# Swapped operands in the attention values, film in two halves, and key tiles projected in halves placed by hand

**Trace summary.** The page is one execution under the profiler, slowest core; times in us unless marked ns, Lnnn a source line. Parts: engine busy times, 40 slices in busy tenths (PEclk is TensorE's granted clock), DMA queues, the critical chain, the costliest instruction groups (busy, mean ns, idle before and its releaser), DMA issues.

```text
span 260.5 us, 5274 instructions
## 1 busy us (share of the span) xinstructions
PE 232.2 (89%) x2100; PEld 142.5 (55%) x2100; DVE 169.2 (65%) x419; ACT 153.2 (59%) x260; POOL 45.3 (17%) x72
## 2 busy tenths in 40 slices
PE   7799979399999988999889999999999998888875
PEld 2333325399754434367587666666666666542335
DVE  4598997999933254633764878778787780144571
ACT  6669986966825974825376556665566656500140
POOL 8885994000000010000310000000000000000120
PEclk9999999779999999999999999999999999968997
DMA  5999102000909000004999999979999896600000
GB/s 128 227 321 431 75 0 84 0 0 10 356 0 357 8 0 0 0 3 62 99 138 104 125 100 129 115 103 118 98 112 107 101 114 200 292 3 0 1 1 5
DMA packets 5663, 26.88 MB, mean 103 GB/s; under 512 B 2083, under 2 KB 2628, under 8 KB 3942
## 3 DMA queue, kind: packets, MB, share of 16 engines
q1 hardware_dynamic: 5638, 26.54, 52.9%
HBM read 16.84 MB, written 0.03 MB: 65 GB/s over the span
## 4 chain that ended last, share of the span: by engine, by line
PE 60%; DVE 17%; ACT 10%; POOL 4%; DMA 4%; issue 3%; POOLq 1%; SPq 0%; DVEq 0%
PE B L1116 32%; PE A L1116 22%; DVE mid L759 4%; ACT probs L657 4%; DMA ctxT<-in_ctxT 4%; ACT probs L567 1%; DVE top L768 1%; POOL ctxT L380 1%; DVE mid L775 1%; PE B L1344 1%; DVE probs L846 1%; POOL rstd L377 1%; PE B L1459 1%; PE A L1161 1%; PE A L1224 1%
## 5 line engine op out<-in xcount | busy, mean ns | idle before, releaser
L1000 DVE TENSOR_REDUCE mx<-B 128x1 f32<-128x512 f32 (+1 forms) x104 | 65.0, 656 | 17.6 <-PE B L1116 17.0
L657 ACT ACTIVATE probs<-A 128x896 f32<-128x896 f32 x56 | 50.6, 917 | 26.7 <-PE A L1116 26.4
L377 POOL TENSOR_TENSOR rstd<-ve,mhalf 64x1 f32<-64x1 f32 x9 | 5.2, 574 | 188.7 <-DVE ve L694 181.9
L1116 PE MATMUL B<-probs,scores 128*32 128x128 f32 x736 | 34.0, 280 | 2.5 <-ACT probs L657 2.5
L1116 PE MATMUL B<-scores,moe_w 128*128 128x512 bf16 (+1 forms) x96 | 26.0, 354 | 0.4 <-DVE mx L1000 0.4
L1116 PE MATMUL A<-ctxT,qq 97*128 97x512 f32 (+1 forms) x52 | 22.8, 582 | 2.3 <-DMA ctxT<-in_ctxT 1.6
L1116 PEld LDWEIGHTS B<-probs,scores 128*32 128x32 f32 x736 | 19.0, 109 | 10.0 <-ACT probs L657 5.8
L759 DVE MAX8 mid<-scores 128x8 f32<-128x196 f32 x64 | 17.7, 348 | 3.0 <-ACT scores L492 3.0
L1116 PEld LDWEIGHTS A<-ctxT,qq 97*128 97x128 f32 x52 | 9.3, 189 | 16.1 <-issue 7.4
L846 DVE SCALAR_TENSOR_TENSOR probs<-scores,top,probs 128x512 f32<-128x512 f32 (+1 forms) x26 | 17.5, 716 | 0.1
L492 ACT ACTIVATE scores<-A 128x512 f32<-128x512 f32 (+1 forms) x26 | 13.9, 576 | 5.2 <-PE A L1116 5.0
(11 more groups left out here) (374 smaller groups left out, 372.0 us busy)
## 6 DMA issues: line engine op xcount, KB each, us to landing
ctxT<-scores SPq DMA_DIRECT2D x20, 148.0 KB, 4.7
ctxn<-in_ctxn SPq DMA_DIRECT2D x1, 2352.0 KB, 19.3
moe_w<-in_moe_w SPq DMA_DIRECT2D x1, 2304.0 KB, 8.5
ctxn<-in_moe_w SPq DMA_DIRECT2D x1, 2304.0 KB, 9.2
scores<-in_e_gu SPq DMA_DIRECT2D x1, 2048.0 KB, 8.7
ctxn<-scores SPq DMA_DIRECT2D x10, 148.0 KB, 4.6
moe_w<-scores SPq DMA_DIRECT2D x10, 148.0 KB, 4.8
blob_m<-in_blob_m SPq DMA_DIRECT2D x1, 1467.0 KB, 14.4
```

The source lines that it names most:

```text
L377: nc.gpsimd.tensor_tensor(rstd[:, :], ve[:, :], mhalf[0:T, :], ALU.pow).then_inc(S["rstd_ready"], 1)
L657: A_(probs[:, (n % RING) * 1024:(n % RING) * 1024 + w], A[:, 2 * (n % 2):2 * (n % 2) + 2, :].rearrange("p a b -> p (a b)")[:, 0:w], ACT.Ex ...
L1000: V.tensor_reduce(mx[:, m, t:t + 1], bank[:, 0:SB0[t][1]], AX_X, ALU.max).then_inc(S["max_used"], 1)
L1116: return mm(out_, lhsT, rhs, start=start, stop=stop)
```

**Starting point.**

- median of 3 runs: 260.38 us (260.24 to 261.11)
- the profiled execution, whole: 262.31 us
- its span, first to last instruction: 260.5 us
- PE busy: 232.2 us, 89% of the span, 2100 products
- DVE busy: 169.2 us, 65%
- ACT busy: 153.2 us, 59%
- mean granted clock of PE: 0.967 of full

**Task.**

```python
# layer 1 (x: 64x128, ctx: 6272x96)
attn = scatter(softmax(top_k(Q @ K.T, 32)))          # 4 heads, 6272 columns
c_t  = attn.mean(heads) @ (ctx @ Wv)
u    = layernorm(x) * (1 + g*scale_in) + g*shift_in   # scale_in, shift_in  = c_t @ W_film_in  + b
y    = s4d(u)                                         # convolution over the tokens, through a spectrum
y    = y * (1 + g*scale_out) + g*shift_out            # scale_out, shift_out = c_t @ W_film_out + b
xt   = x + y
xt   = xt + gelu(layernorm(xt) @ W1 + b1) @ W2 + b2   # the MLP
x    = x + layernorm(xt)
# layer 2: gated low-rank block with a running sum, layer 3: mixture of 8 experts, top 2, and a shared one
# layer 4: 16 heads over the whole context
k    = ctx @ Wk + bk                                  # 6272 keys, independent of all the above
```

**Change tried.** The operands of `values` change places: `attnT` is stationary (128 columns), the context streams (96 columns), and the sum comes out as `c2`, 128 by 96; the copy, the transpose and the semaphores of `c2T` go. The film is two products of 256 columns, in the banks A2 and B1, each with its own signal, its bias rows move from group 10 to group 2, and DVE copies the output's scale to `f2` early, so that `y1` is one instruction. A key tile from 3 to 11 is projected in two products of 256 columns. The table of places goes for these tiles; every half, every subtraction and every copy is written out at its place. The first half of tile 3 stands in group 11 of the attention; the copy of the spectrum `kf` on ACT moves ahead of the last three `evac_attn`. The spins of this stage go, and the fill `weights` ahead of the groups has 18 products of ones, not 6.

```diff
-FILL = {"x0": 9, "x0T": 1, "q0": 1, "qq0": 2, "flag": 6, "weights": 6, "n3": 2, "acc": 3, "n4T": 1, "v2": 3, "s2": 5, "pT": 2, "o2": 1, "y2": 8, "u6T": 1}
-SPIN = {"c2T": 2, "c2": 2, "cT": 1, "hT": 2, "ut": 3, "g1": 2, "vT": 2, "turn": 1, "down": 1, "x3": 3}
+FILL = {"x0": 9, "x0T": 1, "q0": 1, "qq0": 2, "flag": 6, "weights": 18, "n3": 2, "acc": 3, "n4T": 1, "v2": 3, "s2": 5, "pT": 2, "o2": 1, "y2": 8, "u6T": 1}
+SPIN = {"turn": 1, "down": 1, "x3": 3}
...
-FILM_AT = 10
+FILM_AT = 2
 K_EARLY = 3
-K_AT = {"early": (0, 4), "flag": (4, 5), "film": (3, 5), "xf": (5, 6), "y": (6, 8), "up": (8, 9), "mlp": (9, 11), "moe": (11, 12), "vT": (12, 13),
-        "route": (13, 14), "up1": (14, 15)}
+K_AT = {"early": (0, 4), "flag": (4, 5)}
...
-        c2T = sb("c2T", [DC, P]); c2 = sb("c2", [P, DC])
+        c2 = sb("c2", [P, DC]); f2 = sb("f2", [T, D])
...
+        film = [A[0:T, 2, 0:2 * D], B[1][0:T, 0:2 * D]]
...
+            act.wait_ge(S["kf_ps"], 2)
+            A_(kf[:, :, :], A[0:FREQ, 3, 2 * D:4 * D].rearrange("p (c d) -> p c d", c=2), ACT.Copy).then_inc(S["kf_sb"], 1)
             for b in range(len(GROUPS) - EVAC_LAG, len(GROUPS)):
                 evac_attn(b)
-            act.wait_ge(S["kf_ps"], 2)
-            A_(kf[:, :, :], A[0:FREQ, 3, 2 * D:4 * D].rearrange("p (c d) -> p c d", c=2), ACT.Copy).then_inc(S["kf_sb"], 1)
 
             def evac_values(b):
...
-            for place in ("film", "xf", "y"):
-                keys_at(place)
+            key_hi(3)
+            key_mid(3)
+            key_hi(4)
+            key_low(3)
+            key_mid(4)
+            key_hi(5)
+            key_low(4)
+            key_mid(5)
+            key_hi(6)
+            key_hi(7)
 
             act.wait_ge(S["pre0_ready"], 1)
             A_(hid0[:, :], pre0[:, :], ACT.Gelu).then_inc(S["gelu0_ready"], 1)
-            for place in ("up", "mlp"):
-                keys_at(place)
+            key_low(5)
+            key_mid(6)
+            key_hi(8)
+            key_mid(7)
+            key_hi(9)
+            key_low(6)
+            key_mid(8)
+            key_low(7)
+            key_hi(10)
 
             act.wait_ge(S["g2_pre"], 1)
             A_(ge2[:, :], gpre[:, :], ACT.Exp, scale=-1.0).then_inc(S["g2_exp"], 1)
-            keys_at("moe")
-            keys_at("vT")
+            key_mid(9)
+            key_low(8)
+            key_hi(11)
+            key_mid(10)
+            key_low(9)
+            key_hi(12)
+            key_low(10)
 
             act.wait_ge(S["route_pre"], 1)
             A_(rex[:, :], rpre[:, :], ACT.Exp, scale=-1.0).then_inc(S["route_exp"], 1)
-            keys_at("route")
+            key_mid(11)
+            key_mid(12)
 
...
             moe_raw(0)
-            keys_at("up1")
+            key_low(11)
+            key_low(12)
...
-            dve.wait_ge(S["c2T_ps"], 1)
-            V.tensor_copy(c2T[:, :], B[0][0:DC, 0:P]).then_inc(S["c2T_sb"], 1)
             dve.wait_ge(S["c2_ps"], 1)
-            V.tensor_copy(c2[:, :], B[1][:, 0:DC]).then_inc(S["c2_sb"], 1)
+            V.tensor_copy(c2[:, :], B[0][:, 0:DC]).then_inc(S["c2_sb"], 1)
             dve.wait_ge(S["cT_ps"], 1)
             V.tensor_scalar(cT[:, :], B[0][0:DC, P:P + T], W["gate"][0:DC, :], None, ALU.mult).then_inc(S["cT_sb"], 1)
 
             dve.wait_ge(S["film_ps"], 1)
-            link(V.tensor_tensor(xm[:, :], xin[:, :], B[3][0:T, 0:D], ALU.mult))
-            V.tensor_tensor(xm2[:, :], xm[:, :], B[3][0:T, D:2 * D], ALU.add).then_inc(S["xm_ready"], 1)
-            link(V.tensor_tensor(sh[:, :], x0[:, :], B[3][0:T, 3 * D:4 * D], ALU.add))
+            link(V.tensor_tensor(xm[:, :], xin[:, :], film[0][:, 0:D], ALU.mult))
+            V.tensor_tensor(xm2[:, :], xm[:, :], film[0][:, D:2 * D], ALU.add).then_inc(S["xm_ready"], 1)
+            dve.wait_ge(S["film_ps"], 2)
+            V.tensor_copy(f2[:, :], film[1][:, 0:D])
+            link(V.tensor_tensor(sh[:, :], x0[:, :], film[1][:, D:2 * D], ALU.add))
...
-            link(V.tensor_copy(y1[:, :], B[1][0:T, 0:D]))
-            link(V.tensor_tensor(y1[:, :], y1[:, :], B[3][0:T, 2 * D:3 * D], ALU.mult))
+            link(V.tensor_tensor(y1[:, :], B[1][0:T, 0:D], f2[:, :], ALU.mult))
...
-            def key_raw(n):
+            def key_raw(n, half=None):
                 if n >= K_EARLY + 4:
                     pe.wait_ge(S["k_low"], n - 3)
                 if n == 3:
                     pe.wait_ge(S["kf_sb"], 2)
                 s, w = SB0[n]
-                one(key_bank(n), W["wk1"], ctxT[:, s:s + w]).then_inc(S["k_ps"], 1)
+                a, b = (0, w) if half is None else (half * BANK // 2, (half + 1) * BANK // 2)
+                ins = one(key_bank(n)[:, a:b], W["wk1"], ctxT[:, s + a:s + b], start=(a == 0), stop=(b == w))
+                if b == w:
+                    ins.then_inc(S["k_ps"], 1)
...
+            def minus_hi(n):
+                key_minus(n, 0, "k_hi", "k_rest")
+
+            def minus_mid(n):
+                key_minus(n, 1, "k_mid", "k_left")
...
                 pe.wait_ge(S["attnT_sb"], b + 1)
                 for i, c in enumerate(GROUPS[b]):
-                    last = one(B[0][0:DC, 0:P], ctxn[:, c * DC:(c + 1) * DC], attnT[:, b % 3, i * P:(i + 1) * P],
+                    last = one(B[0][:, 0:DC], attnT[:, b % 3, i * P:(i + 1) * P], ctxn[:, c * DC:(c + 1) * DC],
...
+                if b == len(GROUPS) - 2:
+                    key_raw(3, 0)
...
                     pe.wait_ge(S["film_row"], 2)
-                    one(B[3][0:T, :], one_at["film_b"][:, 0:T], W["film_1"], stop=False)
+                    pe.wait_ge(S["wcf_sb"], 1)
+                    for i in range(2):
+                        one(film[i], one_at["film_b"][:, 0:T], W["film_1"][:, 2 * i * D:2 * (i + 1) * D], stop=False)
...
-            values(len(GROUPS) - 1).then_inc(S["c2T_ps"], 1)
+            values(len(GROUPS) - 1).then_inc(S["c2_ps"], 1)
             pe.wait_ge(S["flag_ps"], 1)
             pe.wait_ge(S["topk_final"], 1)
-            spin("c2T", B[1])
-            pe.wait_ge(S["c2T_sb"], 1)
-            nc.tensor.transpose(B[1][:, 0:DC], c2T[:, :], W["ident"][0:DC, 0:DC]).then_inc(S["c2_ps"], 1)
-            spin("c2", B[0])
+            key_raw(3, 1)
             pe.wait_ge(S["c2_sb"], 1)
             pe.wait_ge(S["sel0_ready"], 1)
             one(B[0][0:DC, P:P + T], c2[:, :], seln[:, :]).then_inc(S["cT_ps"], 1)
...
-            spin("cT", B[1])
+            key_raw(4, 0)
             pe.wait_ge(S["cT_sb"], 1)
             pe.wait_ge(S["wcf_sb"], 1)
-            one(B[3][0:T, :], cT[:, :], wcf[:, :], start=False).then_inc(S["film_ps"], 1)
-            project_keys("film")
-            keep_clock_up("film")
+            for i in range(2):
+                one(film[i], cT[:, :], wcf[:, 2 * i * D:2 * (i + 1) * D], start=False).then_inc(S["film_ps"], 1)
+            minus_hi(3)
+            key_raw(4, 1)
             pe.wait_ge(S["xm_ready"], 1)
             for c in range(2):
                 last = one(B[2][0:FREQ, c * D:(c + 1) * D], W["dft_x"][:, c * FREQ:(c + 1) * FREQ], xm2[:, :])
             last.then_inc(S["xf_ps"], 1)
-            project_keys("xf")
-            keep_clock_up("xf")
+            key_raw(5, 0)
+            minus_mid(3)
+            minus_hi(4)
             pe.wait_ge(S["prod_ready"], 1)
             yo = B[1][0:T, 0:D]
             one(yo, W["idft"][:, 0:T], pa[:, 0, :], stop=False)
             one(yo, W["idft"][:, T:2 * T], pb[:, 1, :], start=False, stop=False)
             one(yo, W["idft"][:, 2 * T:], pb[:, 0, :], start=False, stop=False)
             one(yo, W["idft"][:, 2 * T:], pa[:, 1, :], start=False).then_inc(S["y_ps"], 1)
-            project_keys("y")
-            keep_clock_up("y")
+            key_raw(5, 1)
+            minus_mid(4)
+            key_raw(6, 0)
+            key_raw(6, 1)
+            minus_hi(5)
+            key_raw(7, 0)
             pe.wait_ge(S["norm_ready"], 2)
             nc.tensor.transpose(B[2][:, 0:T], hn[:, :], idT).then_inc(S["tokT_ps"], 1)
-            spin("hT", B[0])
+            key_raw(7, 1)
             pe.wait_ge(S["tokT_sb"], 2)
             for c in range(4):
                 last = one(B[3][:, c * T:(c + 1) * T], W["w1"][:, c * P:(c + 1) * P], hT[:, :])
             last.then_inc(S["up0_ps"], 1)
-            project_keys("up")
-            keep_clock_up("up")
             one(B[2][0:T, 0:D], one_at["b2"][:, 0:T], W["b2"], stop=False)
+            minus_mid(5)
+            minus_hi(6)
+            key_raw(8, 0)
             pe.wait_ge(S["gelu0_ready"], 1)
             for c in range(4):
                 last = one(B[2][0:T, 0:D], hid0[:, c * T:(c + 1) * T], W["w2"][:, c * D:(c + 1) * D],
                            start=False, stop=(c == 3))
             last.then_inc(S["mlp0_ps"], 1)
-            project_keys("mlp")
-            keep_clock_up("mlp")
+            key_raw(8, 1)
+            minus_hi(7)
+            key_raw(9, 0)
+            key_raw(9, 1)
+            minus_mid(6)
+            minus_hi(8)
```

(47 more changed lines are left out.)

**Outcome.** The kernel now needs 0.99% less time.

Thirteen executions of each kernel on one chip: before 260.61 us median (259.80 to 262.52), changed 259.30 us (257.10 to 263.75); the ratio is 0.9901, 95% interval [0.9871, 0.9930]. By the ratio the change is faster by about 2.6 us; the forecast was 4.45. The ratio leaves out three executions of the changed kernel that took over 1.5% longer than its fastest, 261.86, 263.25 and 263.75 us; with them the medians differ by 1.3 us only. Executions of the changed kernel scatter much more than those of the old one, and the profiled one is that of 263.25 us, with a span of 261.5. That this profile is slower than the one of before, 262.31, is itself the most useful thing in it.

A forecast was written before the change was run, and what follows sets the result against it. DVE was taken to bound the group loop, then one thread of short steps that PE meets with key work, plus a clock fall. Terms sum to 4.45 us against the 260.38 median: 255.9 us, range 253.9 to 258.7.

The forecast's parts named there:

- tail of the loop: film row, swap, copy and transpose: End of the group loop: moved bias row gains 0.5, swap loses 0.15, removed copy and transpose gain 0.69; 1.05 us.
- film halves and forward transform: Behind the loop: `xm` needs only the first film half, 0.5; less PE work before the forward transform, 0.8 us.
- backward transform: Behind the spectrum's products: PE has less key work ahead of the backward transform; gain 0.5 us.
- `y1` and the transpose of `hn`: After the backward transform: one copy and its link go, 0.3; less PE work before `hn`'s transpose, 0.5 us.
- Gelu and `W2`: Gelu's table load waits behind `key_hi(7)`, loss 0.3; PE is free about when Gelu ends, gain 0.65 us.
- `W2` to `ut`: From the `W2` product to `ut`: PE's work just fits; 0, with up to 0.6 us of loss, one copy.
- router: Before the router's product: a row and two subtractions nearly covered by `vT`'s two copies; gain 0.75 of 0.83 us.
- router to experts; `c2` copy to film: Stretches between other terms, counted as 0; the experts' start keeps its copies of tiles 11 and 12.
- clock in the loop: Group loop: a fall a little later is no less likely than none; backlog reaches the tail, loss 0.3 us.
- the rival's held steps: Film to router: PE's subtractions and halves wait for ACT copies, 3 us return; gain 1.45, 258.9 us; chance 0.22.
- The forecast's own bounds: Bounds on transform, Gelu, `ut` and loop terms around the forecast, said to make 254.8 to 257.4 us.
- The rival on the other side: Clock falls in the stage or loop tail: one 6.8 us fall loses 3.4, a second gives 262.7; chance 0.05.

The follow-up runs named there:

- the filled kernel: The run groups_filled: the changed kernel with products of ones inside groups 0 and 1; 256.37 us, ratio 0.9790.
- `unswap_filled`: Changed kernel with products of ones in groups 0 and 1, and the old operands of the values with copy and transpose of `c2T`; 258.10 us, 0.9871.
- `groups_filled`: Changed kernel plus products of ones that nothing reads, 6 in group 0 and 3 in group 1; 256.37 us, ratio 0.9790.
- `filmboth_filled`: Changed kernel with products of ones in groups 0 and 1, and DVE waiting for both film halves before `xm`; 257.36 us, ratio 0.9830.
- `whole_filled`: Changed kernel with products of ones in groups 0 and 1, each key tile one 512-column product at its second half's place; 259.28 us, ratio 0.9890.
- `fill6`: Changed kernel with 6 products of ones ahead of the groups, as before, not 18; 259.56 us, ratio 0.9884.
- `unswap_again`: Second run of the changed kernel, groups not filled, with the old operands of the values and the `c2T` copy and transpose; 258.80 us, ratio 0.9874.

**Why the prediction was right, and where it was not.**

The sign was right and most of the stage. The ratio puts the changed kernel at 257.8 on the forecast's base of 260.38, inside the range, and that is in part luck: the forecast had the clock wrong, and the median of all thirteen executions, 259.30, lies above the range. The terms, the last column from the profile of the filled kernel against that of before:

| term | predicted | measured |
|---|---|---|
| tail of the loop: film row, swap, copy and transpose | 1.05 | 1.11 |
| film halves and forward transform | 1.3 | 1.38 |
| backward transform | 0.5 | 0.43 |
| `y1` and the transpose of `hn` | 0.8 | 0.84 |
| Gelu and `W2` | 0.35 | 0.14 |
| `W2` to `ut` | 0 | -0.18 |
| router | 0.75 | 0.34 |
| router to experts; `c2` copy to film | 0 | 0.16 |
| clock in the loop | -0.3 | +0.3, or down to -4.3 |

*Tail.* The loop of the filled kernel is 1.43 us shorter than that of before, 0.32 of it from the clock (31.26 to 30.94 in the old kernel with the new fill). The copy and the transpose were 0.76, 0.69 in the sum; the swap's loss of 0.15 was none, and the rest, 0.35 in place of 0.5, is the moved row. Eight swapped passes take 1.03 us (the filled kernel's row at 51.02), 1.04 with the old operands. The row with only 64 moving columns, which I had taken as the nearest, spoke of another operand shape. The Trainium skill (TensorE: Matmul & The Clock Gate, section LDWEIGHTS) says that a weight load's time goes with its columns, and the traces agree in the direction: a load of `values` lasts 163 ns on average with 96 columns (`unswap_filled`) and 192 with 128 (`groups_filled`). The passes themselves last 275 ns on average in both.

*Film and forward transform.* The sum of the two terms was right, its split wrong: the early half is worth 0 (`filmboth_filled`), since PE, not DVE, decides when the transform starts. The text had said so, and still counted 0.5 for the film. The whole 1.38 comes of what PE does there, 0.43 of it of the halves (`whole_filled`).

*Gelu.* The table load starts 90.66 - 89.11 = 1.55 us behind the transpose, 1.0 before; `key_hi(7)` stands ahead of it as foreseen, but loses 0.55 and not 0.3: the half tile ahead of it takes 0.70 us and not 0.5. *`ut`.* PE waits 0.53 us at 96.40 for ACT's copy of tile 6's last part, the step named as the tightest; 0.18 of it reaches `ut`. *Router.* The gap shrank by 0.53; `vT` came 0.19 later behind `ut`. PE waits for no copy there: the two subtractions ahead of the router's product are still running when `vT` is ready. So of the rival's held steps, 3 us, only the 0.18 at `ut` came; the rest of the 0.8 us that the stage lacks here, at Gelu and the router, are terms of the wrong size. The forecast's own bounds, added up as they stand, would have made 255.0 to 257.7.

*The clock* is the step that failed. "I take a fall a little later as no less likely than none; its backlog would reach the tail with 0 to 1 us: loss 0.3." In the profile a fall a little later is what came. Its price was taken from the old kernel, where DVE hid it, and not from what the changed loop puts into that place: the text moved the film's rows into group 2 and said that later groups absorb them, at full clock. With both together PE falls behind by more than the ring of weights and ACT's queue can hide, and DVE waits 3.5 us. With a low stretch the loop is 34.46 us, without one 29.83: 4.6 us in that profile. The filled kernel wins 5.5 us (0.979 of 261.96), or 4.5 by the ratio of `filmboth_filled`, whose loop and stage are the same (0.983 of 261.84), and the change 2.6, a difference of 1.9 to 2.9. How much of that lies in the loop is open, since no profile of the changed kernel was taken in an execution of 257 to 260 us; that of `fill6`, 260.04 us, has 13.7 us at the lower level and a loop of 33.63. The rival on the other side priced a us at the lower level at 0.5 us where PE decides; 4.6 for 13.7 is a third. And it had the wrong place: it looked to the stage and the tail of the loop, and none of the 26.8 us stages shows a fall.

The scatter of the changed kernel, 257.10 to 263.75, fits that in part. The two executions with the lowest mean clock, 0.947, took 263.25 and 263.75 us, longer than any of the old kernel's thirteen; the three with the highest, 0.98, took 257.81 to 257.89. But 257.10 came with 0.973 and 259.55 too, so the clock is not all of it.

**What to carry to other kernels.**

Work that is moved "where nobody waits for it" should be costed at the lower clock if it lands behind a wait of TensorE; and the wait should be filled up to the place where work is dense, not only ahead of it. When an edit shows no gain, measure the stretches of the profile one by one: here, in one profile, a stage won 3.1 us and a loop upstream lost 3.2, and with nine spare products of ones the loop was 4.6 shorter. And take more than one profile before a stretch is judged: the same kernel's loop took 30.58 and 32.40 us in two. Here the half products were worth 1.23 us where PE's work in front held the next step up, and an earlier signal alone was worth nothing there.

**What the runs showed of the hardware.**

The granted clock stayed at 1.2 GHz from 54 to 66 us of the changed kernel's profile while TensorE's rows fill 0.96 to 1.00 of every stretch, and in `unswap_again` it fell a second time at 58.4 behind stretches filled to 1.00. In these profiles full stretches neither brought the clock back at once nor kept it up.

The same kernel had 0 us at the lower level in the loop of one execution and 6.8 in that of another. The Trainium skill (TensorE: Matmul & The Clock Gate, section What's actually happening) says that the number of slow products at the start of one kernel differs from run to run; these two profiles show such a difference in the middle of one. Five profiles with filled groups, of five different kernels, show no fall in the loop.

An f32 pass took the same time with 96 stationary and 128 moving columns as with the two exchanged, 1.04 and 1.03 us for eight, though its weight loads took 163 ns on average in `unswap_filled` and 192 in `groups_filled`.
